# A graph layer: the gather batches are mixed at other places, and the gates are issued in pairs on two row halves

## The diff under test

Three things are changed. The gates of a group are issued as pairs: for each half `f` of the 256 outputs, unit 2g (rows 0 to 63 of the weights and of HGT) and then unit 2g+1 (rows 64 to 127), each into a bank of its own (0 and 1, where before they were the two halves `f`); the pair of f=1 comes half a group after the pair of f=0. The tanh goes the same way, into four tiles of its own (two of them in wk_sb and wqT_sb). Batch 5's logits move behind the small matrices that open the unit phase, one or two more additions stand ahead of them, and the logits, mixes and additions of batches 1 to 9 stand at other units. `second(0)` (the second half of the first range's choice) moves from the end of unit 6 to behind the gating of unit 7, and the load of b2 stands later on SyncE.

```diff
+        sgs = [[sg[:, f, :] for f in range(NK)], [w[:, :, :].rearrange("p k c -> p (k c)") for w in (wk_sb, wqT_sb)]]
...
-        A2_LOGITS, A2_ALPHA, A2_MIX = {3: 2, 7: 3, 12: 4}, {3: 2, 7: 3, 12: 4}, {1: 1, 5: 2, 9: 3}
+        A2_LOGITS, A2_ALPHA, A2_MIX = {4: 2, 9: 3, 12: 4}, {4: 2, 9: 3, 12: 4}, {2: 1, 5: 2, 10: 3}
         A2_ADD = {11: 1}
-        BEFORE_GATHER = {8: 2, 9: 4}
-        B_LOGITS, B_ALPHA, B_MIX = {0: 6, 3: 7, 4: 8, 7: 9}, {1: 6, 4: 7, 5: 8, 8: 9}, {0: 5, 1: 6, 4: 7, 5: 8, 8: 9}
-        SCALED = [0, 0, 0, 0, 1, 2, 3, 4, 5, 7, 9, 10, 11, 12, 13, 14]
-        FIRST, SECOND, COUNTED, PLACED, LISTED = {6: 0, 11: 1}, {6: 0, 12: 1}, {7: 0, 13: 1}, {7: 0, 14: 1}, {10: 0}
+        BEFORE_GATHER = {8: 1, 9: 3}
+        B_LOGITS, B_ALPHA, B_MIX = {0: 6, 2: 7, 4: 8, 5: 9}, {0: 5, 1: 6, 3: 7, 5: 8, 6: 9}, {0: 5, 1: 6, 3: 7, 5: 8, 6: 9}
+        B_ADD = {2: 6, 4: 7, 8: 9, 9: NB}
+        SCALED = [0, 0, 0, 0, 1, 3, 3, 4, 5, 7, 9, 10, 11, 12, 13, 14]
+        FIRST, SECOND, COUNTED, PLACED, LISTED = {6: 0, 11: 1}, {7: 0, 12: 1}, {7: 0, 13: 1}, {7: 0, 14: 1}, {10: 0}
...
+        def gate_no(u, f):
+            return 4 * (u // 2) + 2 * f + u % 2 + 1
...
-                if u == 13:
-                    (wait for stores up to tile 36; load b2)
...
                     for t in range(2):
                         store(t, t, 0)
                         load(t, t, 0)
+                    (wait for stores up to tile 36; load b2)
...
-            alphas(5)
             act.wait_ge(p_dve, DV["half"])
             act.wait_ge(c_tr, 1)
...
-            def gates(u):
-                a, b = UNITS[u]
-                n = (b - a) * P
-                for f in range(NK):
-                    act.wait_ge(b_gate, 2 * u + f + 1)
-                    if u >= 1:
-                        act.wait_ge(b_og, 2 * (u - 1) + f + 1)
-                    nc.scalar.activation(sg[:, f, 0:n], bank[f][:, 0:n], ACT.Tanh, bias=vec[:, 2, f:f + 1], scale=0.5).then_inc(b_sg, 1)
+            def gates(g, f):
+                for j in range(2):
+                    u = 2 * g + j
+                    n = (UNITS[u][1] - UNITS[u][0]) * P
+                    act.wait_ge(b_gate, gate_no(u, f))
+                    if g >= 1:
+                        act.wait_ge(b_og, 2 * (u - 2) + f + 1)
+                    nc.scalar.activation(sgs[j][f][:, 0:n], bank[j][:, 0:n], ACT.Tanh, bias=vec[:, 2, f:f + 1], scale=0.5).then_inc(b_sg, 1)
...
+            gates(0, 0)
             for u in range(NU + 2):
-                if u < NU:
-                    gates(u)
+                if u < NU and u % 2 == 0:
+                    gates(u // 2, 1)
+                if u < NU - 1 and u % 2 == 1:
+                    gates(u // 2 + 1, 0)
...
-            add_rows(3)
+            add_rows(4)
             head_mix(4)
-            head_logits(5)
+            add_rows(5)
...
             nc.vector.tensor_copy(m1[:, 1, :], bank[3][:, 0:C]).then_inc(c_m1c, 1)
+            head_logits(5)
...
             for u in range(NU + 2):
                 if u < NU:
                     gated(u)
-                if u == 0:
-                    add_rows((UNITS[0][1] - 1) // EB + 1)
+                if u in SECOND:
+                    second(SECOND[u])
...
                     scales2(u - 1)
-                    if u < 9:
-                        add_rows((UNITS[u][1] - 1) // EB + 1)
                 if u in B_MIX:
                     head_mix(B_MIX[u])
-                if u == 9:
-                    add_rows(NB)
+                if u in B_ADD:
+                    add_rows(B_ADD[u])
...
-            def gate(u):
-                a, b = UNITS[u]
-                g, half, n = a // GT, a % GT // 4, b - a
-                rows = slice(half * GH, (half + 1) * GH)
-                for f in range(NK):
-                    if u >= 1:
-                        pe.wait_ge(b_sg, 2 * (u - 1) + f + 1)
-                    nc.tensor.matmul(bank[f][:, 0:n * P], wg2_sb[rows, f * P:(f + 1) * P], HGT[rows, g, 0:n * P],
+            def gate(g, f):
+                for j in range(2):
+                    u = 2 * g + j
+                    n = (UNITS[u][1] - UNITS[u][0]) * P
+                    rows = slice(j * GH, (j + 1) * GH)
+                    if g or f:
+                        pe.wait_ge(b_sg, gate_no(u, f - 1) if f else gate_no(u - 2, 1))
+                    nc.tensor.matmul(bank[j][:, 0:n], wg2_sb[rows, f * P:(f + 1) * P], HGT[rows, g, 0:n],
                                      start=True, stop=True).then_inc(b_gate, 1)
...
-            gate(0)
+            gate(0, 0)
...
             for u in range(NU + 1):
-                if u >= 1 and u < NU:
-                    gate(u)
+                if u < NU and u % 2 == 0:
+                    gate(u // 2, 1)
                 if u < NU:
                     mixed(u)
+                if u < NU - 1 and u % 2 == 1:
+                    gate(u // 2 + 1, 0)
                 if u >= 1:
                     proj(u - 1)
```

More of the change, by code:

```diff
@@ L352, in _ @@
                         load(t, t, 0)
+                    for j in range(2):
+                        sp.wait_ge(b_outd[j], stored(36, j))
+                    sp.wait_ge(b_xf, 36)
+                    sp.dma_start(b2_all, b2).then_inc(l_b2, 16)
             def step_w(s, u, h):
@@ L996, in gated @@
                     dve.wait_ge(b_out, 2 * u + f + 1)
-                    dve.wait_ge(b_sg, 2 * u + f + 1)
+                    dve.wait_ge(b_sg, gate_no(u, f))
                     if u >= 2:
                         dve.wait_ge(b_proj, UNITS[u - 2][1])
-                    nc.vector.scalar_tensor_tensor(out=og[:, u % 2, f, 0:n], in0=sg[:, f, 0:n], scalar=1.0, in1=bank[2 + f][:, 0:n],
+                    nc.vector.scalar_tensor_tensor(out=og[:, u % 2, f, 0:n], in0=sgs[u % 2][f][:, 0:n], scalar=1.0, in1=bank[2 + f][:, 0:n],
                                                    op0=ALU.add, op1=ALU.mult).then_inc(b_og, 1)
@@ L1170, in _ @@
                     first(FIRST[u])
-                if u in SECOND:
-                    second(SECOND[u])
                 if u in PLACED:
```

## The program it belongs to

```python
edge_index = jnp.stack([src, dst])
xn = _layernorm(x, axis=-1)                       # x: 6250 x 256, fp32
x = x + _L0_gnn_ref(xn, edge_index, weight, attn_l, attn_r) + _L0_mix_ref(xn[None], ...)[0]
x = x + _L0_ffn_ref(_layernorm(x, axis=-1)[None], ...)[0]

# _L0_gnn_ref: only the first n = 6250 edges count
xt = jnp.matmul(x, weight).reshape(-1, heads, out_ch)            # 4 heads of 64
alpha = softmax(leaky_relu(alpha_l[row] + alpha_r[col], 0.01), axis=1)
out = einsum('nh,nhd->nd', alpha[:n], xt[col[:n]])               # the same for each head

# _L0_mix_ref: linear attention, gated
k = softmax(k, axis=1); context = einsum('bnhd,bnhv->bhdv', k, v)
out = einsum('bnhd,bhdv->bnhv', q, context).reshape(b, n, c)
hgate = gelu(xn @ Wg1 + bg1)                                     # 256 -> 64
gate = sigmoid(hgate @ Wg2 + bg2)                                # 64 -> 256
return out * gate @ Wproj + bproj

# _L0_ffn_ref: 8 experts of 256 -> 1024 -> 256, each row goes to its best 2
```

## The kernel as it stood

| | before |
|---|---|
| time, median of 3 | 1106.29 us |
| the profiled execution: time, span | 1108.8 us, 1107.0 us |
| TensorE busy | 1051.3 us (95%) |
| ScalarE, VectorE, GpSimd busy | 494.9, 368.5, 577.0 us |
| TensorE L1371 (the gates), busy in units 0 to 13 | from 188.5 to 319.5 us of the span |
| first expert matmul (L1448) | 348.07 us |

### Its profile

The page is one execution under the profiler, slowest core; times in us unless marked ns, Lnnn a source line. Parts: engine busy times, 40 slices in busy tenths (PEclk is TensorE's granted clock), DMA queues, the critical chain, the costliest instruction groups (busy, mean ns, idle before and its releaser), DMA issues.

```text
span 1107.0 us, 25005 instructions
## 1 busy us (share of the span) xinstructions
PE 1051.3 (95%) x6224; PEld 913.6 (83%) x6225; DVE 368.5 (33%) x1158; ACT 494.9 (45%) x1423; POOL 577.0 (52%) x582
## 2 busy tenths in 40 slices
PE   8999988798985999999999999999999999999996
PEld 6667877454555899899999999999999999999995
DVE  5562575467862552112111111111111111111111
ACT  2656631244455565344444444444444444444441
POOL 2554778574755765776674444333344444444322
PEclk9999989799996999999999999999999999999998
DMA  9323223265486777877788877777777877777772
GB/s 286 117 79 105 51 56 94 71 191 178 142 283 212 202 224 201 241 224 209 217 251 231 227 227 221 222 224 226 226 227 227 226 223 224 223 224 223 223 210 34
DMA packets 150632, 213.17 MB, mean 193 GB/s; under 512 B 77120, under 2 KB 130368, under 8 KB 136000
## 3 DMA queue, kind: packets, MB, share of 16 engines
q1 hardware_dynamic: 121888, 176.26, 50.8%
q0 software_dynamic: 27456, 36.39, 15.1%
q10 hardware_dynamic: 1248, 0.08, 0.1%
HBM read 164.01 MB, written 48.66 MB: 192 GB/s over the span
## 4 chain that ended last, share of the span: by engine, by line
PE 73%; DMA 7%; POOL 6%; DVE 6%; issue 5%; ACT 1%; DVEq 1%; POOLq 1%; SPq 0%; ACTq 0%
PE bank L1448 29%; PE bank L1459 28%; PE bank L1239 10%; PE bank L1328 4%; POOL slots L492 2%; POOL RING L474 2%; DMA RING<-x4p,GM 1%; POOL RING L477 1%; DMA rows_out<-RING,GM 1%; PE bank L1234 1%; DMA X<-slots 1%; PE bank L1371 1%; POOL RING L522 1%; DMA rows_out<-X 1%; ACT KX L696 1%
## 5 line engine op out<-in xcount | busy, mean ns | idle before, releaser
L752 ACT ACTIVATE HGT<-bank,GM 128x128 f32<-128x128 f32 x840 | 228.1, 383 | 367.3 <-PE bank L1448 367.2
L1459 PE MATMUL bank<-KX,HGT 128*128 x1680 | 379.9, 379 | 0.2 <-ACT HGT L752 0.2
L1459 PEld LDWEIGHTS bank<-KX,HGT 128*128 128x128 f32 x1680 | 311.3, 190 | 38.4 <-issue 0.4
L534 POOL DMA_INDIRECT rows_out<-RING,GM x105 | 167.7, 1598 | 272.0 <-DMA rows_out<-RING,GM 127.5
L1448 PEld LDWEIGHTS bank<-RING,GM 128*128 128x128 f32 x1696 | 199.8, 194 | 16.4 <-issue 14.0
L1448 PE MATMUL bank<-RING,GM 128*128 128x128 f32 x1696 | 200.9, 277 | 12.3 <-issue 11.4
L1448 PEld LDWEIGHTS bank<-RING,X 128*128 128x128 f32 x1664 | 193.7, 192 | 6.9 <-issue 4.4
L1448 PE MATMUL bank<-RING,X 128*128 128x128 f32 x1664 | 194.4, 275 | 3.3 <-issue 3.3
L1182 DVE TENSOR_TENSOR RING<-bank,X 128x256 f32<-128x256 f32 x105 | 44.6, 425 | 355.2 <-PE bank L1459 291.4
L522 POOL DMA_INDIRECT RING<-x4p,GM x105 | 105.6, 1005 | 87.5 <-POOL GM L519 73.5
L721 ACT ACTIVATE RING<-RING,GM 128x128 f32<-128x128 f32 x210 | 108.5, 641 | 27.4 <-DVE RING L1145 27.4
(11 more groups left out here) (232 smaller groups left out, 848.9 us busy)
## 6 DMA issues: line engine op xcount, KB each, us to landing
GM<-w_in SPq DMA_DIRECT2D x53, 1024.0 KB
X<-w_in SPq DMA_DIRECT2D x52, 1024.0 KB
regroup<-RING SPq DMA_DIRECT2D x105, 128.0 KB
RING<-regroup SPq DMA_DIRECT2D x105, 128.0 KB
KX<-w_in SPq DMA_DIRECT2D x8, 1024.0 KB, 5.7
xt_table<-KX SPq DMA_DIRECT2D x7, 1036.0 KB, 4.6
X<-x_in SPq DMA_DIRECT2D x6, 896.0 KB, 10.9
rows_out<-X SPq DMA_DIRECT2D x7, 512.0 KB, 3.5
```

The source lines that it names most:

```text
L534: nc.gpsimd.indirect_dma_start(out=out, out_offset=bass.IndirectOffsetOnAxis(ap=idx[:, 2 + u:3 + u], axis=0), in_=yw[:, u, :], in_offset=N ...
L752: last = nc.scalar.activation(hidT[:, u, c * P:(c + 1) * P], bank[4 + 2 * u + c // HC][:, ds(c % HC * P, P)], ACT.Gelu, bias=b1_sb[:, ds(e ...
L1459: mm = nc.tensor.matmul(bank[1 + u][:, 0:C], hidT[:, u, c * P:(c + 1) * P], w2_all[:, ds(e * (2 * HC * C) + c * C, C)], start=(c == 0), st ...
```

## Timing with the edit

Run time went down by 0.52%.

| | before | after |
|---|---|---|
| time, median (5 runs each) | 1106.29 us | 1100.78 us |
| ratio to before, 95% interval | | 0.9948 [0.9936, 0.9961] |
| profiled execution: time, span | 1108.8, 1107.0 us | 1099.51, 1097.7 us |
| first scatter of a slot (GpSimd), the first range is placed | 282.23 us | 277.43 us |
| first expert matmul | 348.07 us | 343.54 us |

The kernel is 5.5 us faster: forecast were 15 us, and the time lies above the range. The two profiled executions differ by 9.3 us. The one of before (1108.8 us) lies above its five runs, the one of after is the fastest of its own, and the expert tiles, which the change doesn't touch, ran 4.8 us faster in it. The first expert matmul, 4.53 us earlier, fits the medians.

A forecast was written before the change was run, and what follows sets the result against it. The change acts between 188 and 348 us; the expert tiles after it, bound by TensorE, only start earlier. Savings of 9 + 4.5 + 3 - 3, rounded up to 15 us, give 1091 us, range 1081 to 1099 us.

The forecast's parts named there:

- The opening: Start of the unit phase: nearly all of TensorE's 7.98 us gap goes, about 2 us of a slow product may: 8 to 10 us.
- The two row halves: Gates before the first range's placing: halves run side by side, about 1 us a pair, saving 4 to 5 us.
- Moving the second half of the first range's choice: At the first range's count: moving `second(0)` behind the gating returns 2 to 4 us of stall and slow product.
- VectorE might wait for batch 9: Batches 7 and 9 asked for two units sooner, gathers at 12.5 us a batch: 2 to 4 us taken off.
- the later groups: Unit groups after the first range's placing: they help a little, so the sum is rounded up slightly to 15 us.
- The expert tiles: After 348 us: 105 tiles are TensorE's own, move only as a block, and start from the first range's slots.

The follow-up runs named there:

- the opening alone: The kernel before with only batch 5's logits and exponentials moved behind the small matrices: 1099.97 us, ratio 0.9934.

## Looking back

### Why the prediction was wrong

The main cause of the 5.5 us, where 15 us were forecast, is that VectorE was made to wait for the gathered rows of batches 7 and 9: the change asks for them before they can have landed. VectorE stood 4.26 and 4.66 us for them, and TensorE behind it lost 9.9 us in the two groups of units concerned (18.55 and 20.92 us, where an undisturbed group takes 14.78 us). Of the 6.4 us that the opening had brought and the 3.9 us of three groups' pairs, 0.8 us was left before the first range's rows are counted. Once the opening gap was gone, GpSimd's stream of gathers held the pace: batch 9's wait follows from it without a break from 210.34 us on. With the gathers of batches 7 to 9 cut to one tile each, the same kernel took 1093.94 us, 0.9865 of the time before, or 15 us less.

- The opening was to give 8 to 10 us, nearly all of a gap of 7.98 us and 2 us of a slow product behind it. The mechanism was right and the size was not. The copied matrices were ready 7.6 us earlier (197.8 against 205.4 us), but the first product only 4.96 us earlier, as the second gate pair stands ahead of it, 1.14 us idle and 2.04 us at the lower clock; at the first projection it was 6.4 us. Moving batch 5's logits alone, without pairs and without more additions, brought the product 10.36 us forward and to 3.70 us, and the kernel to 1099.97 us. So this one part carries, as far as the intervals tell, the whole gain of the change.
- The two row halves were to run beside each other, about 1 us a pair, and save 4 to 5 us before the first range of rows is placed, that is, given its slots. The first half held: a pair took 1.12 us instead of 1.98 or 1.55 us. The Trainium skill, "TensorEngine Tiling (Array Packing)", section "Key Properties", says that different tiles can run weight loads and matmuls in parallel; the trace agrees, by those numbers. The saving, 1.29 us in each undisturbed group, was there too, but did not arrive. With the gates of before put back, the rest of the change took 1102.92 us, about 1 us more by the ratios, which isn't resolved; where no gather was waited for the pairs were worth 3.9 us (1097.80 against 1093.94 us). Alone on the kernel before they made it slower, 1111.30 us: they put a tanh and a gate between a late gating and the product that waits for it (2.3 us at the one place there where TensorE stood for it), reach the gathers of batch 8 before they land, and put the first product 2.7 us later; slow gather issues in that execution added to it. This dependence stands in the diff and was not priced.
- Moving the second half of the first range's choice was to return 2 to 4 us at the count of that range's rows. From the projection ahead of the count to the first scatter the kernel needed 4.0 us less, 14.05 against 18.05 us, so the sum had this term about right. It doesn't all come from where it was looked for. TensorE's stall fell from 4.25 to 2.96 us, the one after it stayed (1.01 and 1.16 us), the slow product behind took 6.09 us instead of 5.34 us: 0.4 us of these three. The gates between them took 1.47 us instead of 3.78 us. And VectorE went from the count's end to the first scatter in 6.4 instead of 8.6 us, as an addition and batch 9's logits no longer stand between. What the moved choice is worth by itself is not separated: the stretch was 12.2 to 16.9 us in the five kernels that had it moved, 15.8 to 18.1 us in the three that hadn't.
- VectorE might wait for batch 9: 2 to 4 us were taken off. This is the step that failed. It was priced as one wait, with gathers at 12.5 us a batch. Batches came 16.0 and 17.3 us apart, as one issue in each took 1.9 to 2.4 us and the powers (1.68 and 3.63 us) stand in the same stream; the kernel before already shows 16.26 us from batch 7 to batch 8. There were two waits, at batch 7 also for data that landed 3.6 us after the last issue. Each let the clock fall, which cost 1.46 and 1.80 us more on the next product, and the first split a pair, 1.1 us. By the lengths of the two groups it is 9.9 us together, where 3 us stood in the sum.
- The terms add up to 13.5 us; 1.5 us more was put on for the later groups. Nothing of it came: from the first scatter to the first expert matmul it was 65.8 us before and 66.1 us after.
- The expert tiles were to move only as a block and to start from the placing. Right: in all eight kernels the time was that of the first expert matmul and 757 to 760 us.

What stays open: whether batch 5 and the batches behind it can be asked for at units that wait for none of them. With the logits of batches 7 and 9 put back to later units the wait moved to batch 8 (3.48 us) and the time was 1100.13 us; an order in which all three stand late was not run. How much of the waits is GpSimd's pace and how much the landing behind the last issue was not separated by a run. Nor was it run whether the pairs and the opening alone, in the old order, are better than either.

### What to carry to other kernels

When a gap at the front of a phase is closed, look at the engine that feeds the phase at a pace of its own: its stream, with everything in it and not the plain issues alone, says how soon each piece can be asked for, and the landing behind the last issue comes on top. A wait set into an in-order stream can be covered or can cost the engine behind it more than its length: 8.8 us of VectorE's waits let TensorE stand 2.16 us in one kernel, 4.66 us of them cost it 6.0 us (4.18 us idle and 1.80 us on a slow product) in another. And before work is issued in pairs, follow the buffers of the second half back: what it waits for may be one step nearer than it was.

### What was not expected of the hardware

Indirect gathers issued by GpSimd take 0.94 us each and 0.30 us between them, but in the kernel after one issue of each of batches 7, 8 and 9 took 2.35, 1.93 and 2.28 us, with nothing in the trace that it waited for; the kernel before has such issues too (2.20, 2.10 and 2.05 us between 167 and 185 us). From the end of a batch's last issue until a waiting VectorE went on it took 1.4 us with the DMA engines 0.16 busy, 3.6 us at 0.90, 5.7 us at 0.81 and 6.1 us at 0.99. The power of 128x6 numbers took 1.32 us in one place and 2.52 us in another.

Idle time of TensorE can cost almost half of itself again: the product behind a hole of 4.18 us took 1.80 us more than its rule. Its length doesn't decide it alone. In the change with the gates of before, a hole of 2.63 us was followed by a product at its full speed (2.85 us, granted clock 1.00); with the opening alone a hole of 2.16 us was followed by one of 5.40 us instead of 3.70 us (granted clock 0.68).
